# A graph-attention kernel on TensorE: score terms moved to VectorE, feed-forward products split into fp32r, the last layer's two products swapped

**Profile.** How to read it: one execution, slowest core, us unless ns; L and a number is a source line. 1 busy time by engine, 2 the same in 40 slices (tenths; PEclk the granted TensorE clock), 3 DMA queues, 4 the chain that set the end, 5 groups by cost and what they waited for, 6 DMA issues and landing times.

```text
span 942.4 us, 20097 instructions
## 1 busy us (share of the span) xinstructions
PE 895.0 (95%) x6634; PEld 833.8 (88%) x6665; DVE 625.6 (66%) x1518; ACT 685.1 (73%) x1767; POOL 664.3 (70%) x914
## 2 busy tenths in 40 slices
PE   2799999999999999999999999999999999999985
PEld 1699999999999999999999999999999999999964
DVE  5767766666776666677666677666667766666642
ACT  3787777777777777777777777777777777777641
POOL 3566777776777777767787676777767677776752
PEclk9799999999999999999999999999999999999997
DMA  8000011111011111001111100111110111100000
GB/s 272 22 11 19 7 35 34 35 35 35 1 35 35 34 35 34 31 5 35 35 34 35 34 13 24 35 34 34 35 35 2 35 35 34 35 23 24 12 13 23
DMA packets 30135, 31.51 MB, mean 33 GB/s; under 512 B 1856, under 2 KB 28992, under 8 KB 30032
## 3 DMA queue, kind: packets, MB, share of 16 engines
q1 hardware_dynamic: 29776, 29.63, 10.0%
q0 software_dynamic: 256, 0.59, 0.3%
HBM read 21.82 MB, written 8.39 MB: 32 GB/s over the span
## 4 chain that ended last, share of the span: by engine, by line
PE 80%; DVE 9%; issue 5%; ACT 4%; DMA 1%; POOL 0%; SPq 0%; POOLq 0%; DVEq 0%; ACTq 0%
PE ps L1107 73%; DVE f_parts L573 4%; DVE gh_lo L561 3%; PE ps L1228 3%; ACT lend L902 3%; PE ps L1284 1%; PE ps L1181 1%; DMA lend<-in_L_gnn_a_heads 1%; DVE b_mv L555 1%; PE ps L1252 1%; ACT f_parts L914 1%; DVE res L477 0%; PE ps L1235 0%; ACT lend L891 0%; ACT wo_hi L846 0%
## 5 line engine op out<-in xcount | busy, mean ns | idle before, releaser
L355 POOL TENSOR_TENSOR h_lo<-h2v,h_hi 128x512 fp32r<-128x512 f32 x128 | 166.3, 1300 | 64.9 <-ACT h_hi L928 64.9
L1107 PE MATMUL ps<-gh_hi,wh_hi 128*128 128x256 f32 x512 | 156.9, 306 | 8.0 <-DVE gh_lo L561 8.0
L361 POOL TENSOR_SCALAR h2e<-h2e 128x512 f32<-128x512 f32 x128 | 95.9, 750 | 95.3 <-ACT h2e L878 95.3
L1107 PE MATMUL ps<-wo_hi,h_hi 128*128 128x258 f32 x512 | 161.7, 316 | 0.0
L1107 PE MATMUL ps<-wo_hi,h_lo 128*128 128x258 f32 x512 | 145.5, 284 | 0.0
L1107 PE MATMUL ps<-wo_lo,h_hi 128*128 128x258 f32 x512 | 145.2, 284 | 0.0
L1107 PE MATMUL ps<-gh_lo,wh_hi 128*128 128x256 f32 x512 | 142.9, 279 | 0.0
L1107 PE MATMUL ps<-gh_hi,wh_lo 128*128 128x256 f32 x512 | 142.5, 278 | 0.0
L1107 PEld LDWEIGHTS ps<-gh_hi,wh_hi 128*128 128x128 f32 x512 | 96.5, 188 | 14.3 <-DVE gh_lo L561 12.5
L620 DVE SCALAR_TENSOR_TENSOR h2v<-h2e,ps 128x512 f32<-128x512 f32 x128 | 84.6, 680 | 25.2 <-POOL h2e L361 24.7
L1107 PEld LDWEIGHTS ps<-wo_hi,h_hi 128*128 128x128 f32 x512 | 96.9, 189 | 4.9 <-POOL h_lo L355 0.4
(11 more groups left out here) (152 smaller groups left out, 2728.2 us busy)
## 6 DMA issues: line engine op xcount, KB each, us to landing
xa<-in_x SPq DMA_DIRECT2D x32, 256.0 KB, 2.9
xr<-in_x SPq DMA_DIRECT2D x32, 256.0 KB, 3.1
out<-res SPq DMA_DIRECT2D x32, 256.0 KB, 2.2
lend<-in_L_gnn_W_heads SPq DMA_DIRECT2D x4, 256.0 KB, 5.6
lend<-in_L_gnn_a_heads SPq DMA_DIRECT2D x4, 256.0 KB, 7.6
wo<-in_L_gnn_W_out SPq DMA_DIRECT2D x1, 1024.0 KB, 9.9
l1w_sb<-in_L_gnn_W SPq DMA_DIRECT2D x1, 512.0 KB, 10.3
w_sb<-in_L_gnn_w SPq DMA_DIRECT2D x2, 256.0 KB, 8.4
```

Source lines behind the costliest of these rows:

```text
L355: pool.tensor_tensor(h2_lo[:, u, :, :].rearrange("p c n -> p (c n)"), h2v[u % 2][:, :], h2_hi[:, u, :, :].rearrange("p c n -> p (c n)").bi ...
L361: pool.tensor_scalar(h2e[u % 2][:, :], h2e[u % 2][:, :], 1.0, -1.0, ALU.mult, ALU.add).then_inc(S["heads_less"], 1)
L1107: return pe.matmul(out_, lhs, rhs, start=start, stop=stop)
```

**Timings so far.**

- time, median of 3: 944.58 us (944.06 to 945.94)
- profiled execution, its own time: 944.19 us
- its span in the trace: 942.4 us
- granted TensorE clock, mean: 0.987
- TensorE instructions (matmul): 6634
- chain that ended last: PE 80%, DVE 9%, issue 5%, ACT 4%

**Reference program.**

```python
def gat(x, adj, W, a):                      # per head
    Wh = x @ W
    e = (Wh @ a[:O])[:, None] + (Wh @ a[O:])[None, :]
    e = where(e > 0, e, 0.01 * e)
    e = where(adj > 0, e, -1e9)
    return softmax(e, axis=-1) @ Wh

h = relu(layernorm(x))
h = elu(concat([gat(h, adj, W_heads[k], a_heads[k]) for k in range(4)]))
o = elu(gat(h, adj, W_out, a_out))
x = x + layernorm(relu(o @ w1 + b1) @ w2 + b2 + o) * gamma + beta
h3 = relu(layernorm(x))
out = x + deg * (h3 @ Wi.T + b) + adj @ (h3 @ Wj.T)     # deg: row sums of adj
```

**Modification.** The mask and the first score term are no longer products: VectorE adds both to the second term while it moves the scores from PSUM to SBUF, and the leaky step on ScalarE reads them there. The two feed-forward products are made as three fp32r products each, with high and low parts of their operands and weights. The last layer transposes h3, multiplies it by both halves of W, and gathers only the second half; the first is scaled by deg and added on VectorE. The orders of all five loops, the lags of the stages and the PSUM banks are set anew, and some buffers share memory with others that are dead by then. The core of the diff:

```diff
-B_HT = 7
-B_COLS = 7
-B_ROWS = 4
-B_SCORES = (5, 6)
-B_PROBS = (4, 6)
+B_HT = 5
+B_COLS = 5
+B_ROWS = 5
+B_SCORES = (5, 4)
+B_PROBS = (6, 6)
 B_GH = (0, 1, 0, 1)
 B_H2 = (0, 1, 0, 1)
 B_WH2 = (2, 3)
-B_ROWS2 = 4
-B_SCORES2 = 4
+B_ROWS2 = 7
+B_SCORES2 = 6
 B_PROBS2 = 7
-B_OUT = 5
+B_OUT = 7
 B_HIDDEN = 6
-B_FFN = 5
-B_GATHER = (5, 7)
+B_FFN = 7
+B_H3T = 4
+B_M = (4, 6)
...
+            def ov_low(p):
+                wait(pool, "ov_hi", p)
+                pool.tensor_tensor(ov_lo[:, :, :], ov, ov_hi[:, :, :].bitcast(F32), ALU.subtract).then_inc(S["ov_lo"], 1)
+            def hidden_low(p):
+                wait(pool, "hidden_full", p)
+                pool.tensor_tensor(hid_lo[:, :, :], hid, hid_hi[:, :, :].bitcast(F32), ALU.subtract).then_inc(S["hidden_lo"], 1)
...
+            def score_mask(p, b):
+                if p.is_first() and b == 0:
+                    dve.wait_ge(mask_ready, 1)
+                wait(dve, "scores_done", p, b + 1)
+                wait(dve, "exps_done", p, H * (b + 1), lag=1)
+                for hd in range(H):
+                    f1 = G3[0] + b * 2 * H + hd
+                    last = dve.scalar_tensor_tensor(zt[:, b, hd, :], ps[:, B_SCORES[b], hd * P:(hd + 1) * P], f_rep[p.e][:, f1:f1 + 1],
+                                                    mask_bf[:, :], ALU.add, ALU.add)
+                last.then_inc(S["scores_masked"], 1)
...
+            def score_mask2(p):
+                wait(dve, "scores2_done", p)
+                wait(dve, "exps2_done", p, lag=1)
+                for b in range(2):
+                    f1 = G3[0] + b
+                    last = dve.scalar_tensor_tensor(yt[p.e][:, b, :], ps[:, B_SCORES2, b * P:(b + 1) * P], f2_rep[p.e][:, f1:f1 + 1],
+                                                    mask_bf[:, :], ALU.add, ALU.add)
+                last.then_inc(S["scores2_masked"], 1)
...
+            def hidden_whole(p):
+                wait(dve, "hidden_hi", p)
+                wait(dve, "hidden_lo", p, lag=1)
+                for c in range(C):
+                    dve.tensor_scalar(hid[:, c, :], ps[:, B_HIDDEN, c * 2 * P:(c + 1) * 2 * P], b1_col[:, c:c + 1], 0.0,
+                                      ALU.add, ALU.max).then_inc(S["hidden_full"], 1)
...
-            def gd_low(p, b):
-                wait(dve, "gd_hi", p, b + 1)
-                dve.tensor_tensor(gd_lo[:, b, :, :, :], ps[:, B_GATHER[b], :].rearrange("p (c s n) -> p c s n", c=C, s=2),
-                                  gd_hi[:, b, :, :, :].bitcast(F32), ALU.subtract).then_inc(S["gd_lo"], 1)
+            def h3t_low(p):
+                wait(dve, "h3t_hi", p)
+                dve.tensor_tensor(h3_lo[:, :, :], ps[:, B_H3T, :].rearrange("p (c n) -> p c n", c=C),
+                                  h3_hi[:, :, :].bitcast(F32), ALU.subtract).then_inc(S["h3t_lo"], 1)
+            def mj_low(p, b):
+                wait(dve, "mj_hi", p, b + 1)
+                dve.tensor_tensor(mj_lo[:, b, :], ps[:, B_M[b], F:2 * F], mj_hi[:, b, :].bitcast(F32),
+                                  ALU.subtract).then_inc(S["mj_lo"], 1)
+            def add_mi(p, b):
+                wait(dve, "mj_hi", p, b + 1)
+                wait(dve, "x2_plus_bias", p)
+                dve.scalar_tensor_tensor(x2d[p.e][:, b, :], ps[:, B_M[b], 0:F], deg[:, 0:1], x2d[p.e][:, b, :],
+                                         ALU.mult, ALU.add).then_inc(S["mi_added"], 1)
...
             def score_leaky(p, b):
-                wait(act, "scores_done", p, b + 1)
-                wait(act, "exps_done", p, H * (b + 1), lag=1)
-                act.activation(zt[:, b, :, :], ps[:, B_SCORES[b], :].rearrange("p (h m) -> p h m", h=H), ACT.Prelu, alpha=0.01)\
-                   .then_inc(S["scores_leaky"], 1)
+                wait(act, "scores_masked", p, b + 1)
+                act.activation(zt[:, b, :, :], zt[:, b, :, :], ACT.Prelu, alpha=0.01).then_inc(S["scores_leaky"], 1)
...
             def scores(p, b):
                 if p.is_first() and b == 0:
                     pe.wait_ge(rowsel_ready, 1)
-                    pe.wait_ge(mask_ready, 1)
                 wait(pe, "rows_third", p)
                 if b == 0:
-                    wait_bank(p, ("gd_lo", 1, 4), ("y_ready", 1, 3), ("scores_leaky", 1, 1))
+                    wait_bank(p, ("rows_rest", 1, 0))
                 if b == 1:
-                    wait_bank(p, ("at_lo", 2, 1), ("hidden_ready", 2, 3))
-                f1, f2 = b * 2 * H, b * 2 * H + H
-                mm(ps[:, B_SCORES[b], :], ident_bf[:, :], mask_bf[:, :, :].rearrange("p h m -> p (h m)"), True, False)
-                mm(ps[:, B_SCORES[b], :], f_parts[p.e][:, :], rowsel[:, f1:f1 + H, :].rearrange("p h m -> p (h m)"), False, False)
+                    wait_bank(p, ("mi_added", 1, 5), ("result_ready", 1, 6), ("scores_masked", 2, 1))
+                f2 = b * 2 * H + H
                 for hd in range(H):
-                    last = mm(ps[:, B_SCORES[b], hd * P:(hd + 1) * P], rowsel[:, f2 + hd, :], f_parts[p.e][:, :], False, hd == H - 1)
+                    last = mm(ps[:, B_SCORES[b], hd * P:(hd + 1) * P], rowsel[:, f2 + hd, :], f_parts[p.e][:, :], True, True)
...
             def hidden(p, dc):
                 if p.is_first() and dc == 0:
-                    pe.wait_ge(ffn_in, 32)
+                    pe.wait_ge(w_lo_ready, 2)
+                wait(pe, "ov_lo", p)
+                if dc == 0:
+                    wait_bank(p, ("mj_lo", 2, 2), ("at_lo", 2, -2))
+                cols = slice(dc * P, (dc + 1) * P)
+                for c in range(C):
+                    last = three(ps[:, B_HIDDEN, dc * 2 * P:(dc + 1) * 2 * P], (w1_hi[:, c, cols], w1_lo[:, c, cols]),
+                                 (ov_hi[:, c, :], ov_lo[:, c, :]), c == 0, c == C - 1)
+                last.then_inc(S["hidden_done"], 1)
...
-                wait(pe, "hidden_ready", p)
+                wait(pe, "hidden_lo", p)
+                rows = slice(b * P, (b + 1) * P)
                 for c in range(C):
-                    last = mm(ps[:, B_FFN, b * F:(b + 1) * F], hid[p.e][:, c, b * P:(b + 1) * P], w2_sb[:, c, :],
-                              False, b == 1 and c == C - 1)
+                    last = three(ps[:, B_FFN, b * F:(b + 1) * F], (hid_hi[:, c, rows], hid_lo[:, c, rows]),
+                                 (w2_hi[:, c, :], w2_lo[:, c, :]), False, b == 1 and c == C - 1)
...
+            def h3_transposes(p):
+                wait(pe, "h3_ready", p)
+                wait_bank(p, ("result_ready", 1, 1), ("scores_masked", 2, -4))
+                for c in range(C):
+                    for b in range(2):
+                        last = pe.transpose(ps[:, B_H3T, (c * 2 + b) * P:(c * 2 + b + 1) * P],
+                                            h3[p.e][:, b, c * P:(c + 1) * P], ident[:, :])
+                last.then_inc(S["h3t_done"], 1)
+            def mixed(p, b):
                 if p.is_first() and b == 0:
+                    pe.wait_ge(l1w_lo_ready, 2)
+                wait(pe, "h3t_lo", p)
+                if b == 0:
+                    wait_bank(p, ("h3t_lo", 1, 0))
+                if b == 1:
+                    wait_bank(p, ("at_lo", 2, -4), ("scores2_masked", 1, -2), ("hidden_full", 2, -1), ("mj_lo", 2, 1))
+                rows = slice(b * P, (b + 1) * P)
+                for c in range(C):
+                    last = three(ps[:, B_M[b], :].rearrange("p (s o) -> p s o", s=2), (h3_hi[:, c, rows], h3_lo[:, c, rows]),
+                                 (l1w_hi[:, :, c, :], l1w_lo[:, :, c, :]), c == 0, c == C - 1)
+                last.then_inc(S["m_done"], 1)
+            def gather(p):
+                if p.is_first():
                     pe.wait_ge(adj_rows_ready, 1)
-                    pe.wait_ge(deg_weights_ready, 2)
-                wait(pe, "h3_lo", p)
-                if b == 0:
-                    wait_bank(p, ("y_ready", 1, -1), ("scores_leaky", 1, -3), ("gd_lo", 1, 1))
-                if b == 1:
-                    wait_bank(p, ("cols_copied", 1, -4), ("probs2_copied", 1, -1), ("gd_lo", 2, 1))
-                right = adj_deg[:, :, :].rearrange("p s n -> p (s n)")
-                for c in range(C):
-                    cols = slice(c * P, (c + 1) * P)
-                    mm(ps[:, B_GATHER[b], c * F:(c + 1) * F], h3_hi[:, b, cols], right, True, False)
-                    last = mm(ps[:, B_GATHER[b], c * F:(c + 1) * F], h3_lo[:, b, cols], right, False, True)
-                last.then_inc(S["gather_done"], 1)
-            def last_product(p, b, s):
-                if b == s == 0:
-                    wait(pe, "gd_lo", p)
-                if b == s == 0:
-                    wait_bank(p, ("scores2_leaky", 1, -2), ("rows_rest", 1, -4), ("result_ready", 1, 1))
-                for c in range(C):
-                    last = three(ps[:, B_LAST, b * F:(b + 1) * F], (gd_hi[:, b, c, s, :], gd_lo[:, b, c, s, :]),
-                                 (l1w_hi[:, 1 - s, c, :], l1w_lo[:, 1 - s, c, :]),
```

(357 more changed lines are left out.)

256 lines of the change are left out of this document (78 added, 178 removed).

**Effect.** Change in run time: -3.8%.

The changed kernel takes 909.26 us against 944.93 us, a ratio of 0.9618 (0.9599 to 0.9637): 35.7 us less. Both times are medians of four executions; one of the changed kernel's took 2892.04 us, for which no profile was kept, and the ratio goes by the other three (908.14 to 909.48 us). The profiled execution took 909.05 us, its span is 907.2 us, the mean granted TensorE clock 0.989.

A forecast was written before the change was run, and what follows sets the result against it. The prediction took TensorE's issue to bound the kernel: 1.7 to 1.8 us less per pair, times 32 about 56 us, takes 944.6 to 888 us; 7 us for VectorE waits gives 895 us, range 877 to 922 us.

The forecast's parts named there:

- the mechanism: TensorE sets the time, busy 895.0 of 942.4 us; issuing 1.7 to 1.8 us less per pair shortens the kernel.
- the feed-forward products: On TensorE, twelve split products take 1.44 us against 1.73 us per four plain fp32; both stages save 0.58 us per pair.
- two 512-wide products: On TensorE, dropping mask and first-score products of both score blocks saves 0.23 us each, 0.92 us per pair.
- The second layer's two products: On TensorE, dropping the two 256-wide score products of the second layer saves about 0.23 us per pair.
- the last layer: On TensorE, 32 products of 256 columns become four transposes, twelve 512-column products and two 512 gathers; time stays level.
- the 7 us added for waits: Allowance on the whole kernel: VectorE, at over 90% load, can no longer hide every wait; 7 us added.
- VectorE's load: Added score operations bring VectorE about 4.7 us on top of 19.6 us per pair: 24.2 of some 26 us.
- the estimate of 0.29 us: On VectorE, each of ten 128x128 score operations takes 0.29 us, estimated from 0.42 us for 256 and 0.68 us for 512 columns.
- the prediction's sum: TensorE's savings of 1.7 to 1.8 us per pair, times 32 about 56 us, take 944.6 to 888 us.

**Why the prediction was right, and which term was mis-sized.**

The forecast was 895 us within 877 to 922 us; the kernel takes 909.26 us. The direction and the mechanism hold, but the gain is 35.7 us where some 50 us were forecast.

The main cause of the gain: TensorE issues less per pair, and TensorE sets the time. In steady state it is busy for 25.58 us of a step where it was busy for 27.43 us. Two undoings show that this is what counts. With the feed-forward products alone made plain fp32 again the changed kernel took 925.87 us, 16.6 us more; the prediction had put 0.58 us per pair, 18.6 us, on them. With two 512-wide products alone put back ahead of each block of first-layer scores, their cost without their use, it took 937.17 us, 27.9 us more; the prediction had 0.92 us per pair, 29.4 us. These two terms were right within 2 us. The second layer's two products (0.23 us per pair, 7.4 us by the prediction) and the last layer, which was held to be level, were not run by themselves.

The term that was mis-sized is the 7 us added for waits because VectorE would be over 90% full: the wait cost 22.2 us, and for another reason. TensorE waits 25.4 us for one single result, the third of the three bf16 parts of the second layer's score rows, in 29 waits of up to 1.2 us. VectorE needs 1.36 us for it in place of 0.29 us. It is not late for want of time, it is held: the operation reads two tensors from SBUF, and it comes up 0.07 us after GpSimd has begun a 1.27 us subtraction; it ends 0.16 us after that. The new order makes this happen in 28 of 32 steps, because the hidden layer of the feed-forward part, which VectorE makes one 0.20 us copy ahead of it, is the very operation that releases GpSimd's subtraction. Made right behind the second part instead, ahead of the hidden layer, the operation takes 0.29 us, TensorE's wait is gone, and the kernel takes 887.02 us, 22.2 us less. With GpSimd's subtraction alone put behind another step of GpSimd, the operation also takes 0.29 us, though VectorE's order is untouched; there TensorE waited 24.9 us for the subtraction's own result, and the time stayed at 911.89 us.

The Trainium skill says this on its page "SBUF — State Buffer", section "Who interferes with whom": a VectorE instruction with two SBUF inputs contends with a GpSimd instruction that reads SBUF, and whichever issues first keeps the other out to its end. The trace agrees: 1.36 us where GpSimd's subtraction began 0.07 us earlier, 0.29 us without it, and 0.29 us too in the last three steps, where VectorE began 0.05 us earlier.

VectorE's load was also overstated: 24.2 us per pair were forecast, and it is busy for 757.1 us, 23.7 us per pair, of which 1.07 us is time in which the one operation is held. With that operation moved it is 722.2 us, 22.6 us per pair, about 88% of a 25.56 us step, and between 90 and 800 us TensorE waits for 0.4 us in all. Four 128x128 score operations take 1.12 us together, 0.28 us each, near the estimate of 0.29 us; their records, 0.34 us each, overlap, so sums of mean durations come out too high.

Per step the books read: 27.74 us before, 26.45 us after, 25.56 us with the collision gone. Before its addition for waits the prediction's sum came to 888 us, and that the kernel without the collision takes 887.02 us is in part luck. The sum had 1.7 to 1.8 us per pair; the step fell by 2.18 us. TensorE's busy time makes up 1.87 us of that. The other 0.31 us was idle time of the step before, most of it one wait of 0.2 us per step for a low half that VectorE makes (8.0 us in 28 waits over the whole run), and that it would go was in no term. Against it stand the fill and the drain: in the changed kernel it is 63.6 us from the start to the first product of the second layer's scores where it was 60.8 us, and 42.8 us from the last one to the end where it was 37.8 us. These 7.8 us were in no term either, no run isolated them, and their cause stays open.

**What to carry to other kernels.**

When an engine that sets the time is relieved, look among the helper engines for a pair of operations that one release starts together. Here a VectorE operation with two SBUF inputs stood one short copy behind the operation that lets GpSimd go, and met GpSimd's subtraction in 28 of 32 steps; in the three where the copy was missing, VectorE began first and was not held. A duration far above its twin's (here 1357 ns against 289 ns for the same shape) is a sign of time held, though the profile counts it as busy, and moving the operation ahead of the hidden layer was worth 22 us. Moving GpSimd's operation back instead was worth nothing, since TensorE then waited for that. A load of 88% on a helper brought no wait here.

**What the hardware showed that was not expected.**

An operation of 32x128 values, 0.29 us, was held to 1.36 us and cost TensorE 0.87 us per step, three times its own length. A VectorE cast with a single SBUF input stretches in the same way: making the second part of the first layer's rows takes 0.92 us in the changed kernel, where the same form for the second layer takes 0.22 us; no TensorE wait hangs on it there. It ends 0.09 us after the GpSimd subtraction that began 0.46 us ahead of it, and so in nearly every step; no run isolated it.

```profile
L594 DVE CAST f_parts<-f_rest 64x128 bf16<-64x128 f32 x15 | 13.8, 922 | 0.5
...
L594 DVE CAST g_parts<-g_rest 64x128 bf16<-64x128 f32 x15 | 3.4, 224 | 0.5
```

```profile
403.97 1.30 POOL L363 TENSOR_TENSOR h_lo<-h2v,h_hi 128x512 fp32r<-128x512 f32 x1
...
404.43 0.93 DVE L594 CAST f_parts<-f_rest 64x128 bf16<-64x128 f32 x1
```

The kernel before had this already, and longer: there the same cast took 1.34 us, and the chain that ended last runs through it for 4% of the span. So the sign stood in the profile before the change.

```profile
L573 DVE CAST f_parts<-f_rest 64x128 bf16<-64x128 f32 x14 | 18.8, 1340 | 0.4
```
